# Decoder layer on one core: weighted values moved to the end of PE's step, layer chains started 70 slots apart, third batch's expert chunks in four PSUM banks

## The edit

In PE's step the order becomes: turn the probabilities, q and k, v, output of n-1, scores, weighted values; ACT and DVE take the v and o pieces in the matching slots. The chains start at slots 190, 260, 330 and 393 (before: 190, 266, 342, 389), and most offsets in a chain grow by two to five slots. Chunks have tables of slots of their own; those of batch 2 stand at offsets 24 to 60 of chain 3, singly or in twos and threes between its pieces, and go round over four banks (`link`, `score`, `ptp`, `o_ps`) in place of one, so that a chunk waits for the scaling of the one four before it. The third layer norm of batch 2 comes at offset 72 of chain 3, behind the second norm of chain 3. In the last chain DVE, not POOL, adds x1 to h. Some waits follow the banks.

```diff
 PER = 6
-X1_AT = [181, 193, 289, 385]
-CHAIN_AT = [190, 266, 342, 389]
+X1_AT = [184, 196, 292, 388]
+CHAIN_AT = [190, 260, 330, 393]
 STATS, RSTD, NORM = 0, 1, 4
 X1T, AMAX, SMOOTH, UNSMOOTH, SW, SX = 0, 2, 3, 5, 5, 6
-ROWS, ROWMAX, ROUND_AT, CLIP = 9, 11, 12, 14
-ROWS_W, ROWMAX_W, ROUND_W, CLIP_W = 15, 17, 18, 20
-QTURN, QT, QTURN_W, QT_W, SPREAD, SPREAD_READ = 21, 22, 24, 25, 27, 28
-MM1, DEQ1, TANH, ACTIVE, AMAX2, SMOOTH2, UNSMOOTH2, SDW, SA = 30, 32, 33, 35, 36, 37, 39, 39, 40
-ROWS2, ROWMAX2, ROUND2, CLIP2 = 43, 45, 46, 48
-QTURN2, QT2, SPREAD2, SPREAD_READ2 = 50, 51, 53, 54
-MM2, DEQ2, ADD2, STATS2, RSTD2, NORM2 = 56, 58, 59, 62, 63, 66
-X2T, X2HI, X2LO, GATE, READ, ROUTE, PLACES, ROUTE_EXP, SHARES = 68, 70, 71, 73, 75, 76, 77, 77, 79
-FFN, SCALE_AT, ADD_AT = 80, 82, 83
-STATS3, RSTD3, NORM3, STORE = 107, 108, 111, 112
-GU_NEXT, DW_NEXT = 34, 42
+ROWS, ROWMAX, ROUND_AT, CLIP = 11, 13, 14, 16
+ROWS_W, ROWMAX_W, ROUND_W, CLIP_W = 17, 19, 20, 22
+QTURN, QT, QTURN_W, QT_W, SPREAD, SPREAD_READ = 23, 24, 26, 27, 29, 30
+MM1, DEQ1, TANH, ACTIVE, AMAX2, SMOOTH2, UNSMOOTH2, SDW, SA = 32, 34, 35, 37, 38, 39, 41, 41, 42
+ROWS2, ROWMAX2, ROUND2, CLIP2 = 45, 47, 48, 50
+QTURN2, QT2, SPREAD2, SPREAD_READ2 = 53, 54, 56, 57
+MM2, DEQ2, ADD2, STATS2, RSTD2, NORM2 = 59, 61, 62, 64, 65, 68
+X2T, X2HI, X2LO, GATE, READ, ROUTE, PLACES, ROUTE_EXP, SHARES = 71, 73, 74, 77, 79, 80, 81, 81, 83
+GU_NEXT, DW_NEXT = 38, 44
 GU_FIRST, DW_FIRST = 120, 124
 XT_AT = {2: 168, 3: 183}
-END = CHAIN_AT[3] + 120
+END = CHAIN_AT[3] + 124
+
...
+
+FFN_AT = [[CHAIN_AT[g] + 84 + 3 * f for f in range(FS)] for g in range(2)] + [
+    [CHAIN_AT[3] + t for t in (24, 27, 33, 34, 35, 46, 47, 60)], [CHAIN_AT[3] + GATE + 1] * FS]
+SCALE_AT = [[s + 2 for s in FFN_AT[g]] for g in range(3)] + [[CHAIN_AT[3] + 86 + 2 * f for f in range(FS)]]
+ADD_AT = [[s + 1 for s in SCALE_AT[g]] for g in range(B)]
+STATS3_AT = [CHAIN_AT[0] + 111, CHAIN_AT[1] + 111, CHAIN_AT[3] + 72, CHAIN_AT[3] + 111]
+RSTD3, NORM3, STORE = 1, 4, 5
...
-
-            return link_ps[:, :] if g == 0 else bank_w(g)
+            return link_ps[:, :] if g < B - 1 else bank_w(g)
...
+        spare_banks = [link_ps[:, :], flat(score), flat(ptp), o_bank[:, :]]
+
         def f_bank(g, f):
-            return last_banks[f] if g == B - 1 else link_ps[:, :]
+            return last_banks[f] if g == B - 1 else spare_banks[f % 4] if g == 2 else link_ps[:, :]
...
                         load_dw(g + 2)
+                    t = s - STATS3_AT[g]
                     if g < B - 1 and t == STORE or g == B - 1 and t in (STORE, STORE + 2):
...
                         smooth_weights(g, 1)
-                    if t == ADD2:
+                    if t == ADD2 and g < B - 1:
                         pool.wait_ge(h_made, g + 1)
...
                     for f in range(FS):
-                        if t == ADD_AT + (3 * f if g < B - 1 else 2 * f):
+                        if s == ADD_AT[g][f]:
                             add_chunk(g, f)
+                    t = s - STATS3_AT[g]
                     if g < B - 1 and t == RSTD3:
...
                 elif g < B - 1:
-                    pe.wait_ge(gate_read, g)
+
+                    pe.wait_ge(dw_t_made, g + 1)
                 for k in range(KT):
...
                         pe.wait_ge(x1_made, 2)
+                    elif g < B - 1:
+                        pe.wait_ge(gate_read, g)
                 else:
...
                 pe.wait_ge(x2t_low, g + 1)
-                if g < B - 1:
-                    pe.wait_ge(dw_t_made, g + 2)
+                if g < B - 2:
+
+                    pe.wait_ge(x_smoothed, 2 * g + 3)
+                elif g == B - 2:
+                    pe.wait_ge(dw_t_made, B)
                 for j in range(TB):
...
                     pe.wait_ge(gate_read, g + 1)
-                    if f:
+                    if g < 2 and f:
                         pe.wait_ge(f_scaled, FS * g + f)
+                    elif g == 2 and f >= 4:
+                        pe.wait_ge(f_scaled, FS * g + f - 3)
+                elif f == 0:
+                    pe.wait_ge(f_scaled, FS * g)
                 elif f == 4:
                     pe.wait_ge(gate_read, g)
-                elif f == 5:
-                    pe.wait_ge(f_scaled, FS * g)
                 elif f == 6:
...
                     for f in range(FS):
-                        if t == (FFN + 3 * f if g < B - 1 else GATE + 1):
+                        if s == FFN_AT[g][f]:
                             chunk(g, f)
...
                 tail(PER * n + 2)
+                if 0 <= n + 2 < STEPS:
+                    project_v((n + 2) // 2, n % 2)
+                tail(PER * n + 3)
                 if 0 <= n - 1:
                     project_out(n - 1)
-                tail(PER * n + 3)
+                tail(PER * n + 4)
+                if 0 <= n + 2 < STEPS:
+                    scores(n + 2)
+                tail(PER * n + 5)
                 if 0 <= n < STEPS:
                     weigh(n)
-                tail(PER * n + 4)
-                if 0 <= n + 2 < STEPS:
-                    if n + 2 == 0:
-                        pe.wait_ge(xt_low, 2)
-                    scores(n + 2)
-                tail(PER * n + 5)
-                if 0 <= n + 2 < STEPS:
-                    project_v((n + 2) // 2, n % 2)
             for s in range(PER * (STEPS + 1), END):
...
                     for f in range(FS):
-                        if t == SCALE_AT + (3 * f if g < B - 1 else 2 * f):
+                        if s == SCALE_AT[g][f]:
                             scale_chunk(g, f)
...
                 tail(PER * n + 3)
-                if 0 <= n < STEPS:
-                    high_o(n)
+                if n % 2 == 1 and (n + 2) // 2 < UNITS and n >= -1:
+                    high_v((n + 2) // 2)
                 tail(PER * n + 4)
...
                 tail(PER * n + 5)
-                if n % 2 == 1 and (n + 2) // 2 < UNITS and n >= -1:
-                    high_v((n + 2) // 2)
+                if 0 <= n < STEPS:
+                    high_o(n)
             for s in range(PER * (STEPS + 1), END):
...
                     if t == STATS2:
-                        dve.wait_ge(h_summed, g + 1)
+                        if g < B - 1:
+                            dve.wait_ge(h_summed, g + 1)
+                        else:
+                            dve.wait_ge(h_made, g + 1)
+                            then(dve.tensor_tensor(h[:, :, :], h[:, :, :], x1[g % 2][:, :, :], ALU.add))
                         statistics(1, h)
...
                         shares(g)
+                    t = s - STATS3_AT[g]
                     if g < B - 1:
-                        if t == STATS3:
+                        if t == 0:
                             dve.wait_ge(sum_made, TB * (g + 1))
...
                         for j in range(TB):
-                            if t == STATS3 + 2 * j:
+                            if t == 2 * j:
                                 mix_last(j)
...
                 tail(PER * n + 4)
+                if n % 2 == 1 and (n + 2) // 2 < UNITS and n >= -1:
+                    low_v((n + 2) // 2)
                 if 0 <= n + 2 < STEPS:
                     maxima(n + 2)
+                tail(PER * n + 5)
                 if 0 <= n < STEPS:
                     low_o(n)
-                tail(PER * n + 5)
-                if n % 2 == 1 and (n + 2) // 2 < UNITS and n >= -1:
-                    low_v((n + 2) // 2)
             for s in range(PER * (STEPS + 1), END):
```

## The computation

```python
# 1: attention, 16 heads of 128, fp4 codes times block scales as weights
q, k, v = x @ wq + bq, x @ wk + bk, x @ wv + bv
attn = softmax(einsum('bqhd,bkhd->bhqk', q, k) / sqrt(128))
x = layernorm(x + einsum('bhqk,bkhd->bqhd', attn, v).reshape(B, S, 2048) @ wo + bo)
# 2: per batch an expert whose two products are SmoothQuant int8 (128 inner columns)
h = smooth_quant_linear(x, guw)              # scales by column, then by row, round, clip, product
gate, up = split(h, 2)
x = layernorm(x + smooth_quant_linear(silu(gate) * up, dw))
# 3: routed FFN: dense W plus, for the top 2 of 8 experts, a sparse matrix that the expert owns
logits = clip(x @ gate_w.T, -50, 50); top_w, top_idx = top_k(logits, 2); rw = softmax(top_w)
vals = einsum('tk,tks->ts', rw, (softmax(mix) @ atoms * sigmoid(importance))[top_idx])
x = layernorm(x + x @ W.T + segment_sum((x[:, cols] * vals).T, rows).T)
```

## Baseline

| | |
|---|---|
| time, median of 3 runs | 533.8 us (531.34 to 537.57) |
| the profiled execution's own time | 526.44 us |
| its span | 524.7 us, mean granted clock 0.945 |
| PE busy | 427.9 us (82%) |
| DVE, ACT, POOL busy | 311.9, 301.7, 293.9 us |
| PE busy in 20 to 415 us | 358.3 of 395 us |
| PE busy in 450 to 485 us, granted clock | 18.21 of 35 us, 0.79 |
| PE busy in 485 to 525 us, granted clock | 22.69 of 40 us, 0.76 |
| chain that ended last, by engine | PE 42%, POOL 19%, DVE 13%, ACT 12%, issue 9% |

### Profiler output for the unedited kernel

One profiled execution on the slowest core, in us unless ns is written; L12 is line 12 of the kernel. 1 busy time (PEld: TensorE's weight loads), 2 busy tenths in 40 slices (PEclk: granted clock), 3 DMA queues, 4 the chain that ended last, 5 costly groups with the idle time before them and its releaser, 6 DMA issues.

```text
span 524.7 us, 9128 instructions
## 1 busy us (share of the span) xinstructions
PE 427.9 (82%) x3121; PEld 399.6 (76%) x3121; DVE 311.9 (59%) x734; ACT 301.7 (57%) x784; POOL 293.9 (56%) x369
## 2 busy tenths in 40 slices
PE   1679998889899979889979799998799894456465
PEld 1679998889899979879879799987798783344354
DVE  1346759586676746677777466587566536433225
ACT  2256345576676689667665666767555762343221
POOL 4076244898988868465555534684736653205514
PEclk9989898999999999999989999999999999589768
DMA  7426993243534551015422400133340000000000
GB/s 178 120 67 195 184 221 105 75 94 82 122 95 131 171 159 42 1 41 100 120 82 87 87 2 1 35 115 102 75 81 8 1 0 21 1 0 0 1 20 20
DMA packets 42093, 39.96 MB, mean 76 GB/s; under 512 B 7344, under 2 KB 40568, under 8 KB 41592
## 3 DMA queue, kind: packets, MB, share of 16 engines
q1 hardware_dynamic: 38736, 37.12, 27.7%
q0 software_dynamic: 2624, 1.72, 2.1%
q10 hardware_dynamic: 688, 0.55, 0.4%
HBM read 36.15 MB, written 3.22 MB: 75 GB/s over the span
## 4 chain that ended last, share of the span: by engine, by line
PE 42%; POOL 19%; DVE 13%; ACT 12%; issue 9%; DMA 2%; SPq 1%; POOLq 0%; ACTq 0%; DVEq 0%
POOL w_lo L445 4%; POOL prob L458 4%; POOL table L468 3%; ACT prob L1011 3%; PE qk_ps L611 3%; PE link L611 3%; PE ptp L670 2%; PE qk_ps L613 2%; PE qk_ps L612 2%; PE link L613 2%; PE link L612 2%; POOL code L441 2%; PE out_ps L611 2%; PE out_ps L613 2%; PE out_ps L612 2%
## 5 line engine op out<-in xcount | busy, mean ns | idle before, releaser
L458 POOL TENSOR_SCALAR prob<-prob,rinv 128x256 f32<-128x256 f32 x128 | 71.5, 603 | 92.9 <-DVE rinv L1251 92.6
L445 POOL TENSOR_TENSOR w_lo<-code,w_hi 128x512 fp32r<-128x512 f32 x55 | 78.0, 1419 | 47.2 <-ACT w_hi L990 46.4
L611 PE MATMUL qk_ps<-xt_hi,w_hi 128*128 128x256 f32 x256 | 79.4, 310 | 15.2 <-POOL w_lo L445 7.6
L1257 DVE SCALAR_TENSOR_TENSOR qk_lo<-qk_ps,bias,qk_hi 128x256 fp32r<-128x256 f32 x128 | 55.8, 476 | 54.0 <-ACT qk_hi L1021 53.9
L613 PE MATMUL qk_ps<-xt_hi,w_lo 128*128 128x256 f32 x256 | 74.0, 289 | 0.0
L612 PE MATMUL qk_ps<-xt_lo,w_hi 128*128 128x256 f32 x256 | 73.9, 289 | 0.0
L1021 ACT ACTIVATE qk_hi<-qk_ps,bias 128x256 fp32r<-128x256 f32 x128 | 54.4, 485 | 22.9 <-PE qk_ps L613 22.5
L611 PEld LDWEIGHTS qk_ps<-xt_hi,w_hi 128*128 128x128 f32 x256 | 50.3, 196 | 18.6 <-POOL w_lo L445 9.2
L1269 DVE TENSOR_REDUCE negmax<-score 128x2 f32<-128x512 f32 x64 | 43.9, 686 | 33.3 <-PE score L613 33.0
L1011 ACT ACTIVATE prob<-score,negmax 128x256 f32<-128x256 f32 x128 | 60.5, 486 | 2.5 <-DVE negmax L1269 2.5
L1029 ACT ACTIVATE o_hi<-o_ps,bias 128x256 fp32r<-128x256 f32 x64 | 30.8, 482 | 49.9 <-PE o_ps L613 49.7
(11 more groups left out here) (292 smaller groups left out, 1327.7 us busy)
## 6 DMA issues: line engine op xcount, KB each, us to landing
code<-in_L_attn_wq_codes SPq DMA_DIRECT2D x14, 256.0 KB, 2.5
scal<-in_L_attn_wq_scales SPq DMA_DIRECT2D x56, 64.0 KB, 3.4
code<-in_L_attn_wv_codes SPq DMA_DIRECT2D x14, 256.0 KB, 2.5
scal<-in_L_attn_wv_scales SPq DMA_DIRECT2D x56, 64.0 KB, 3.2
code<-in_L_attn_wo_codes SPq DMA_DIRECT2D x14, 256.0 KB, 2.6
scal<-in_L_attn_wo_scales SPq DMA_DIRECT2D x56, 64.0 KB, 2.3
code<-in_L_attn_wk_codes SPq DMA_DIRECT2D x13, 256.0 KB, 2.5
scal<-in_L_attn_wk_scales SPq DMA_DIRECT2D x52, 64.0 KB, 3.6
```

What stands on the lines that cost most here:

```text
L445: pool.tensor_tensor(weights(c, w_lo_sb), code[c % STAGES][:, :], weights(c, w_hi_sb).bitcast(F32), ALU.subtract).then_inc(w_lo["pool"], 1)
L458: pool.tensor_scalar(prob[n % 2][:, q, :], prob[n % 2][:, q, :], rinv[n % 2][:, q:q + 1], 1.0, ALU.mult, ALU.mult).then_inc(prob_made, 1)
L611: pe.matmul(dst, lh, rh, start=start, stop=False)
L1257: dve.scalar_tensor_tensor(qk_lo[n % 2][:, m, :], qk_ps[:, m, :], bias[:, at:at + 1], qk_hi[n % 2][:, m, :].bitcast(F32), ALU.add, ALU.sub ...
```

## Expected

PE was taken to bound the attention, the last chain's latency the part behind it. Gains of 4 and 12.3 us less 3 made about 13 us off 533.8: 520.5 us, range 512 to 530.

## On the chip

Slower: a run takes 1.0% more time than it did.

The changed kernel is slower: the ratio of its time to that of the kernel before is 1.010, with a 95% interval of 1.0076 to 1.0125 (20 runs each; medians 537.03 and 534.44 us). The forecast was 520.5 us.

What follows compares the result with a forecast made beforehand.

Steps and rivals of the forecast that it cites:

- the new order in the attention: Attention: weighted values last give the low part of the probabilities more cover; 6.4 us at most, about 4 gained.
- 12.3 less 3 at the end: Behind the attention: last chain's latency falls 12.3 us; 3 us taken back for chunks still to be made and scaled.
- starting the chains closer: Chain 2, twelve slots earlier, leaves about 1 us less behind the attention and costs it about as much.
- a PE that gets ahead meets them sooner: Attention: waits for POOL stay and PE meets them sooner, so only about 4 of 6.4 us remain gained.
- The three intervals: Last chain: reciprocal to row maxima 4 us less, clip to product's reading some 5, addition of x1 on DVE 3.3.
- 3 us back for the chunks: Behind the attention: the same eight chunks must still be made and scaled, at a clock near 0.8; costs 3 us.
- The strongest way to the other side: Attention: denser chains and later o delay PE 0.3 us per step, 19 us, ending near 540; slower by over 1% 0.05.

Runs made afterwards that it cites:

- the first three experiments: Old order of the step in the changed kernel, 1.0118; new order alone in the kernel before, 1.016; changed end alone in the kernel before, 0.9957.

## Afterwards

### Why the prediction was wrong

The forecast was 13 us off 533.8: 4 from the new order in the attention, 12.3 less 3 at the end, and nothing, on balance, for starting the chains closer. The measured ratio is 1.010, about 5 us longer. Of the 19 us between the two, the runs place about 16, as an estimate: 5 at the chunks of batch 0, 4 that the order did not gain, and 7 at the end, where the changed end alone gave a ratio of 0.9957, 2.3 us, for the 9.3 forecast. The rest is open.

**The main cause: the chunks' slots in the step.** The prediction priced what leaves the end and took the closer chains as even, 1 us off the end for 1 us in the attention. It did not ask where in a step the pieces would land, and so put that at nothing; this is the step that failed first. Chain 0 starts where it did, but its grown offsets moved batch 0's eight chunks (products whose one bank ACT must read out before the next) from slots 0 and 3 of a six-slot step to slots 4 and 1, and their scaling on ACT from slots 2 and 5 to 0 and 3. All eight use one PSUM bank, so each must wait for the scaling of the one before. Scaled at slot 0, a chunk stands on ACT behind the copy of the probabilities that PE has just turned, and the next chunk stands on PE behind a single projection: the way PE, ACT, ACT, PE has almost no other work to hide behind. The trace has waits ahead of all seven chunks behind the first, 5.0 us in all, where the kernel before has none, and the three steps from 46 to 49 took 29.5 us against 24.5. With these chunks alone moved two slots on, these waits fell to 0.7 us, the same three steps took 23.9 us and the ratio was 0.9967 (0.9913 to 1.0021) instead of 1.010. From step 46 to the end of the span the changed kernel's trace had 7.0 us more than before (219.4 for 212.4); with batch 0's chunks moved it had 2.2 more (214.6), with batch 1's moved too 0.1 (212.5). That is the shown cause of most of the slowdown. Single runs at like granted clocks say the same: with the old order in the changed kernel, whose chunks wait as much, 533.96 us at 0.945 against 527.70 at 0.946 for the kernel before on that chip; with batch 0's chunks moved, 531.37 at 0.940 against 530.63 at 0.939. With its chunks back the kernel is about level with the one before, and the rest of the change is no measured gain.

What batch 1's chunks cost is not shown. Moved too, their waits fell from 9.1 us to 6.0 (4.0 before the change) and the ratio was 0.9842 (0.9732 to 0.9952), but these four runs had the higher granted clocks, 0.927 to 0.949 against 0.908 to 0.939, and the profiled one is from step 46 on as long as the kernel before. No run took away the wait of the gate products for the scaling of the next chain's x1, either: the change adds it, it was 2.2 and 1.9 us for batches 0 and 1 where 0.6 and 0.8 had been waited, and the kernels with moved chunks keep it.

The Trainium skill, page PSUM — Partial Sum Buffer, section Engine vs sequencer instructions, says that the queues of ScalarE, VectorE and GpSimdE are strict FIFO and that TensorE's matmuls start and complete in program order. The trace agrees: PE ran nothing in the 1.63 us for which ACT's scaling held the chunk's first matmul.

**The new order: a wait was right, its price was not.** The prediction had PE gain about 4 of 6.4 us (10.7 over the whole span) of waiting for the low part of the probabilities. That wait did vanish. But with the new order alone in the kernel before, the waits for lowered weights, the low parts of q and k, of o and of v, the scores and the probabilities came to 26.0 us, the same as before the change, and the time was 1.016 (1.0086 to 1.0233) of it, most of which goes with lower granted clocks (0.915 to 0.921; at 0.921 that kernel took 537.10 and 538.82 us, the kernel before 533.31 to 536.69 at 0.921 to 0.924). Putting the old order back into the changed kernel changed nothing that can be measured (1.0118 against 1.010, intervals overlapping). The order gained nothing that shows; whether it costs in itself is open, since 3.8 us of the longer trace of the kernel with the new order alone came from the end, which the edit hardly touches and which ran at a granted clock of 0.69 against 0.77. The failed step is the one that took a removed wait for removed time; the prediction named "a PE that gets ahead meets them sooner" and left 4 us all the same.

**The end: the mechanism was right, what had to be given back was undersized.** The three intervals that the prediction summed to 12.3 us did shrink, by 13.0: PE's turning of the rows 3.8, from clip to product 5.9, the addition of x1 3.3. It took 3 us back for the chunks; 6.0 came back. From the turning of x1 to the normalising of x2, chain 3 took 45.2 us in place of 52.2. Of the 6.0, 2.4 lie ahead of the second product (28.5 us to its smoothing in place of 26.1), 1.3 in the rounding, where ACT scaled a chunk first, and 2.3 at the norm: DVE had the statistics of h, but POOL still summed the last chunk. POOL's timeline of the changed kernel:

```profile
506.02 1.26 POOL L537 TENSOR_TENSOR acc<-acc,part 128x512 f32<-128x512 f32 x1 [2.87 <-ACT part L1194]
507.46 0.73 POOL L540 TENSOR_TENSOR acc<-acc 128x256 f32<-128x256 f32 x1 [0.18 <-POOL acc L537]
508.26 0.72 POOL L544 TENSOR_TENSOR x<-x,acc 128x256 f32<-128x256 f32 x1
509.07 0.23 POOL L498 TENSOR_SCALAR var<-mv 128x2 f32<-128x2 f32 x1
```

The wait moved from the addition to the power behind it. The end as a whole became 6.5 us shorter (82.1 for 88.6). The new end alone in the kernel before gave a ratio of 0.9957 (0.9906 to 1.0007), 2.3 us and not 9. Its end took 88.9 us at a granted clock of 0.70, that of the whole change 82.1 at 0.71: the 6.8 us between them are put here to chain 2 starting twelve slots sooner, which the prediction had at 1 us off the end for 1 us in the attention; no run moved chain 2 alone. With the chunks of batches 0 and 1 moved back, the trace from step 46 on has 8.2 us less behind the attention, the changed end included, and 8.3 more in it. So the exchange came out about even, as forecast, but several times as large.

**The strongest way to the other side** was named as denser chains and a later o, 0.3 us in each of 64 steps. It was not spread: up to step 46 no loss shows beyond what the same program varies by, and 13.4 us came in the 17 steps behind it, about half of them given back by the end, 6.5 us shorter.

### What to carry to other kernels

Where one engine's order is fixed by slots in a repeating step, moving a chain by a few slots is also a change of phase: for each piece that hands a single buffer back and forth, write down what stands on both engines between the hand-over and the next use, before and after, and keep the phase that hides it. A wait that a reordering removes is worth nothing until the sum of that engine's waits falls. Where the ratio of a few runs is about a per cent, lay their granted clocks beside those of the other kernel's before a cause is named. When an addition is taken from a busy engine, look at what that engine does next for the same chain: here its next task waited behind the same queue.

### What the runs showed of the hardware

The end of the kernel, with PE lightly loaded, ran at one of two levels of clock, and which level met which piece differed between the profiled executions of two kernels whose ends are nearly the same program. PE's view of 470 to 480 us (length, PE busy, granted clock, DMA share, GB/s), before and then with the new order alone, whose end comes about eight us later:

```profile
470.00:480.00 10.00, 5.34 (x22) 1.00 0.00 0
```

```profile
470.00:480.00 10.00, 8.88 (x38) 0.54 0.00 0
```

The gate products, at 465.13 us before, followed each other at 0.12 us, the full level of 2.4 GHz; at 473.60 us in the other kernel they did at 0.22 us, near 1.2 GHz, after 6.3 us in which PE had waited for x2, and twelve turnings. Before, PE had waited 6.3 us and made the same twelve turnings at that place too. Over the whole end the two clocks were 0.77 and 0.69 and the times 88.6 and 92.4 us: 3.8 us between two runs of nearly the same instructions, as much as the effects looked for here. Over whole executions, the 13 of the kernel before on the chip of the first three experiments went from 527.11 us at a granted clock of 0.942 to 538.29 at 0.911. The Trainium skill, page TensorE: Matmul & The Clock Gate, section What's actually happening, says that the ratio of passed clock pulses is set by how busy PE has been recently; the traces agree in kind: in both the low level stood behind the wait of 6.3 us, and in one of them it was left before the gate products, in the other behind them.
